# Decayed matrices as the moving operand, two heads in two halves of the columns, and the skip term written into their bank by ScalarE

### Which function is being tuned?

```python
def mamba2(x, ...):                      # d_inner 512, d_state 128, 8 heads of 64
    z, xBC, dt = split(x @ W_in.T)
    xs, Bm, Cm = split(silu(depthwise_causal_conv(xBC, conv_w, conv_b)))
    dt = softplus(dt + dt_bias); A = -exp(A_log)
    y = ssd(xs * dt, dt * A, Bm, Cm)     # chunks of 128 tokens
    y = y + Dskip * xs
    y = y * silu(z)
    y = y * rsqrt(mean(y * y) + EPS) * norm_w
    return y @ W_out.T

def ssd(Xd, Ab, B, C):                   # per chunk c and head h
    Yd = einsum('bcln,bcsn,bhcls,bcshp->bclhp', C, B, exp(segsum(Ab)), Xd)
    ...                                  # states carried from chunk to chunk
    Yo = einsum('bcln,bchpn,bhcl->bclhp', C, states, exp(Acum))
    return Yd + Yo

x = x + mamba2(ln(x), forward) + mamba2(ln(x)[:, ::-1], reverse)[:, ::-1]
x = x + ffn_fp6(ln(x))                   # x and weight quantised in blocks of 32, 256 x 256, + bias
```

### Which lines change?

`diag_m` changes the places of its operands: a head's 64 columns of x times dt become the weights, its decayed matrix of 128 columns the moving operand. The result comes out with channels on the partitions, tokens on the columns: even heads write partitions 0 to 63 of `yt_bank`, odd heads 64 to 127. The skip term is channels first already, so ScalarE writes it, times D, straight into that bank in four pieces (`skip`), and `diag_m` adds on top; `prime_yt` writes the whole bank once with zeros. The `dx` buffer and `diag_t` are gone. ScalarE then takes the bank to SBUF (`take_yt`) and four transposes (`turn_y`) turn it back for `make_y`. The banks of x, of y turned and of the tail are dealt out anew, and all four lists of steps are in a new order.

```diff
--- before.py
+++ after.py
@@ -109,66 +109,67 @@
...
-        turn_ob light_state front_x light_state light_state front_e make_g front_x front_x from_state front_x
-        front_e diag_t to_state diag_m from_state to_state diag_t diag_m front_e from_state front_e diag_t
-        diag_m front_e front_e diag_t to_state diag_m from_state front_x make_g turn_ob front_x from_state
-        front_x diag_t to_state diag_m front_e to_state front_x diag_t from_state diag_m front_e from_state
-        diag_t to_state diag_m turn_u own_rows from_state out_proj diag_t diag_m turn_u turn_u own_rows
-        out_proj own_rows out_proj turn_u own_rows out_proj turn_qd keep_warm ffn keep_warm keep_warm
-        keep_warm turn_qd ffn keep_warm keep_warm turn_qd keep_warm turn_qd ffn ffn""",
+        light_state turn_lx turn_lx project_z light_state light_state front_e light_state front_x make_g
+        light_state front_e prime_yt front_e front_x turn_ob diag_m from_state turn_y to_state diag_m front_x
+        front_e turn_y from_state to_state diag_m front_x front_e front_e from_state keep_warm turn_y to_state
+        diag_m from_state front_x make_g turn_ob front_x turn_y diag_m front_x front_e to_state from_state
+        turn_y diag_m front_x from_state front_e to_state diag_m turn_y to_state from_state own_rows turn_y
+        diag_m turn_u from_state turn_y out_proj turn_u own_rows out_proj turn_u own_rows out_proj turn_u
+        own_rows out_proj turn_qd ffn keep_warm keep_warm keep_warm keep_warm turn_qd ffn keep_warm turn_qd
+        keep_warm turn_qd ffn ffn""",
...
@@ -324,7 +325,7 @@
 
         btl = sb("btl", [P, 2, Q, P])
         bto = sb("bto", [P, 2, Q, P])
-        dx = sb("dx", [P, JI, SEG])
+        yT = sb("yT", [P, 2, DI])
         st = sb("st", [P, 2, 2, DI])
         ssq = sb("ssq", [P, 2])
         ms = sb("ms", [P, 2])
@@ -343,10 +344,11 @@
         turn_bank = lambda i: banks[i % 2]
         proj_bank = lambda i: banks[(2, 3, 4, 6)[i % 4]]
         dt_bank, halo_bank, state_bank, wide_bank = banks[5], banks[7], banks[6], banks[7]
-        x_bank = lambda i: banks[i % 2]
+        light_bank = lambda i: banks[i % 2]
+        x_bank, yt_bank = banks[0], banks[1]
         e_bank = lambda half: banks[2 + half]
         yo_bank, s_bank, yd_bank = banks[4], banks[5], banks[6]
-        tail_bank = lambda i: banks[i % 2]
+        tail_bank = lambda i: banks[(0, 4)[i % 2]]
         ob_bank, g_bank = banks[5], banks[7]
         sum_bank = lambda i: banks[2 + i % 2]
 
@@ -389,7 +391,7 @@
         light_done, state_taken = sem("light_done"), sem("state_taken")
 
         ob_turned, ob_taken, g_made = sem("ob_turned"), sem("ob_taken"), sem("g_made")
-        dx_made, dx_turned = sem("dx_made"), sem("dx_turned")
+        skip_made, yt_primed, yt_ready, yt_taken = sem("skip_made"), sem("yt_primed"), sem("yt_ready"), sem("yt_taken")
         xt_ready, xd_done, xdd_ready = sem("xt_ready"), sem("xd_done"), sem("xdd_ready")
         e_ready, e_taken, m_done = sem("e_ready"), sem("e_taken"), sem("m_done")
         yo_ready, t_done, yd_ready, y_done = sem("yo_ready"), sem("t_done"), sem("yd_ready"), sem("y_done")
@@ -754,9 +756,9 @@
             def turn_lx(i):
                 s, t = divmod(i, Q)
                 pe.wait_ge(cvl_ready, s + 1)
-                take(x_bank(i), lx_taken, i + 1)
+                take(light_bank(i), lx_taken, i + 1)
                 for j in range(JI):
-                    last = pe.transpose(x_bank(i)[:, j * P:(j + 1) * P], light_conv(s)[:, j, t * P:(t + 1) * P], ident)
+                    last = pe.transpose(light_bank(i)[:, j * P:(j + 1) * P], light_conv(s)[:, j, t * P:(t + 1) * P], ident)
                 last.then_inc(lx_turned, 1)
 
             def light_state(i):
@@ -788,9 +790,9 @@
             def front_x(n):
                 cols = slice(chunk(n) * P, (chunk(n) + 1) * P)
                 pe.wait_ge(cvo_ready, direction(n) + 1)
-                take(x_bank(n), xd_done, n + 1)
+                take(x_bank, xd_done, n + 1)
                 for j in range(JI):
-                    last = pe.transpose(x_bank(n)[:, j * P:(j + 1) * P], cvo[:, direction(n), j, cols], ident)
+                    last = pe.transpose(x_bank[:, j * P:(j + 1) * P], cvo[:, direction(n), j, cols], ident)
                 last.then_inc(xt_ready, 1)
 
 
@@ -824,22 +826,29 @@
                 pe.matmul(s_bank[:], bto[:, direction(n), chunk(n), :], xdd[:, i % 2, :],
                           start=True, stop=True).then_inc(s_ready, 1)
 
-            def diag_t(n):
-                cols = slice(chunk(n) * P, (chunk(n) + 1) * P)
-                pe.wait_ge(dx_made, direction(n) + 1)
+            def prime_yt(i):
+
+                after_holder(yt_bank)
+                pe.matmul(yt_bank[:].rearrange("p (t c) -> p t c", t=Q), zeros, wide_zeros,
+                          start=True, stop=True).then_inc(yt_primed, 1)
+
+            def diag_m(n):
+
+                pe.wait_ge(xd_done, n + 1)
+                pe.wait_ge(m_done, n + 1)
+                pe.wait_ge(skip_made, n + 1)
+                take(yt_bank, yt_taken, n + 1)
+                for h in range(HEADS):
+                    j, side = divmod(h, P // HD)
+                    last = pe.matmul(yt_bank[side * HD:(side + 1) * HD, j * P:(j + 1) * P], xd[:, n % 2, h * HD:(h + 1) * HD],
+                                     ee[:, n % 2, h * P:(h + 1) * P], start=False, stop=(h == HEADS - 1), skip_group_check=True)
+                last.then_inc(yt_ready, 1)
+
+            def turn_y(n):
+                pe.wait_ge(yt_taken, n + 1)
                 take(yd_bank, y_done, n + 1)
                 for j in range(JI):
-                    last = pe.matmul(yd_bank[:, j * P:(j + 1) * P], dx[:, j, cols], ident,
-                                     start=(j == 0), stop=False, is_transpose=True, skip_group_check=True)
-                last.then_inc(dx_turned, 1)
-
-            def diag_m(n):
-                pe.wait_ge(xd_done, n + 1)
-                pe.wait_ge(m_done, n + 1)
-                for h in range(HEADS):
-                    last = pe.matmul(yd_bank[:, h * HD:(h + 1) * HD], ee[:, n % 2, h * P:(h + 1) * P],
-                                     xd[:, n % 2, h * HD:(h + 1) * HD],
-                                     start=False, stop=(h == HEADS - 1), skip_group_check=True)
+                    last = pe.transpose(yd_bank[:, j * P:(j + 1) * P], yT[:, n % 2, j * P:(j + 1) * P], ident)
                 last.then_inc(yd_ready, 1)
 
 
@@ -1098,7 +1107,7 @@
                 dve.wait_ge(wl_made, 1)
                 dve.wait_ge(lx_turned, i + 1)
                 need(dve, light_done, i - 1)
-                v.tensor_tensor(heads(xd[:, i % 2, :]), heads(x_bank(i)[:]),
+                v.tensor_tensor(heads(xd[:, i % 2, :]), heads(light_bank(i)[:]),
                                 over_heads(wl[:, i * HEADS:(i + 1) * HEADS]), ALU.mult).then_inc(lx_taken, 1)
 
             def take_state(i):
@@ -1114,9 +1123,9 @@
                 lo = W_LIGHT + direction(n) * W_SEG + chunk(n) * HEADS
                 dve.wait_ge(xt_ready, n + 1)
                 dve.wait_ge(light_done, LIGHT * Q)
-                need(dve, yd_ready, n - 1)
+                need(dve, yt_ready, n - 1)
                 need(dve, xdd_ready, states_before(n - 1) if n > 1 else 0)
-                v.tensor_tensor(heads(xd[:, n % 2, :]), heads(x_bank(n)[:]),
+                v.tensor_tensor(heads(xd[:, n % 2, :]), heads(x_bank[:]),
                                 over_heads(dts[:, lo:lo + HEADS]), ALU.mult).then_inc(xd_done, 1)
 
             def make_m(n):
@@ -1394,17 +1403,26 @@
                 act.wait_ge(ob_turned, d + 1)
                 a.activation(bto[:, d].rearrange("p t n -> p (t n)"), ob_bank[:], ACT.Copy).then_inc(ob_taken, 1)
 
-            def skip(d):
-                act.wait_ge(cvo_ready, d + 1)
-                need(act, dx_turned, d * Q)
+            def skip(n):
+
+                cols = slice(chunk(n) * P, (chunk(n) + 1) * P)
+                act.wait_ge(cvo_ready, direction(n) + 1)
+                act.wait_ge(yt_primed, 1)
+                need(act, yt_taken, n)
                 for j in range(JI):
-                    last = a.activation(dx[:, j, :], cvo[:, d, j, :], ACT.Copy, scale=c("dskip", d * JI + j, 1))
-                last.then_inc(dx_made, 1)
+                    last = a.activation(yt_bank[:, j * P:(j + 1) * P], cvo[:, direction(n), j, cols], ACT.Copy,
+                                        scale=c("dskip", direction(n) * JI + j, 1))
+                last.then_inc(skip_made, 1)
+
+            def take_yt(n):
+                act.wait_ge(yt_ready, n + 1)
+                need(act, yd_ready, n - 1)
+                a.activation(yT[:, n % 2, :], yt_bank[:], ACT.Copy).then_inc(yt_taken, 1)
 
             def decays(n):
                 conv_done(act, convs_through(LIGHT - 1))
                 act.wait_ge(front_made, LIGHT)
-                need(act, yd_ready, n - 1)
```

(87 more changed lines are left out.)

### What did one profiled run look like?

The page is one execution under the profiler, slowest core; times in us unless marked ns, Lnnn a source line. Parts: engine busy times, 40 slices in busy tenths (PEclk is TensorE's granted clock), DMA queues, the critical chain, the costliest instruction groups (busy, mean ns, idle before and its releaser), DMA issues. The chain is left out here.

```text
span 157.7 us, 2654 instructions; the slowest of 8 cores (153.9 to 157.7 us)
## 1 busy us (share of the span) xinstructions
PE 142.3 (90%) x754; PEld 101.6 (64%) x754; DVE 129.6 (82%) x278; ACT 106.1 (67%) x171; POOL 97.3 (62%) x120
## 2 busy tenths in 40 slices
PE   7999399779998598999999998998999999998673
PEld 2459287458785387774576656773877677986441
DVE  0673799999999998965965999998479798999972
ACT  3075579998999999999887970388996523231130
POOL 5113689888955012539836664969999996736432
PEclk9999959999999999999999999999999999999999
DMA  5799940000000000000000000000000000000011
GB/s 121 173 286 338 315 164 2 4 0 2 0 0 2 4 2 0 0 0 0 5 6 5 1 0 0 6 0 2 0 4 0 0 0 4 0 0 2 2 67 67
DMA packets 2894, 6.25 MB, mean 40 GB/s; under 512 B 576, under 2 KB 1344, under 8 KB 2880
## 3 DMA queue, kind: packets, MB, share of 16 engines
q1 hardware_dynamic: 2880, 6.08, 13.0%
HBM read 5.51 MB, written 0.52 MB: 38 GB/s over the span
## 5 line engine op out<-in xcount | busy, mean ns | idle before, releaser
L1541 POOL TENSOR_TENSOR space_o<-space_o,tap 128x512 f32<-128x512 f32 x11 | 14.8, 1354 | 15.2 <-ACT tap L1369 12.3
L630 PE MATMUL bank<-xnh,wih 128*128 128x512 f32 (+1 forms) x50 | 20.1, 401 | 3.8 <-DVE space_o L1072 2.9
L630 PE MATMUL bank<-xnh,wil 128*128 128x512 f32 (+1 forms) x50 | 18.4, 367 | 0.0
L630 PE MATMUL bank<-xnl,wih 128*128 128x512 f32 (+1 forms) x50 | 18.3, 366 | 0.0
L840 PEld LDWEIGHTS bank<-space_x,space_a 128*128 128x128 f32 x128 | 15.3, 192 | 2.7 <-issue 2.6
L1355 ACT ACTIVATE bank<-bank,cb 128x512 f32<-128x512 f32 x21 | 15.6, 755 | 0.2
L840 PE MATMUL bank<-space_x,space_a 128*128 128x64 f32 x128 | 15.3, 273 | 0.0
L630 PEld LDWEIGHTS bank<-xnh,wih 128*128 128x128 f32 x50 | 9.8, 197 | 7.5 <-issue 6.2
L1101 DVE TENSOR_TENSOR space_x<-bank,wl 128x512 f32<-128x512 f32 x12 | 8.0, 688 | 6.3 <-PE bank L768 5.2
L1072 DVE SCALAR_TENSOR_TENSOR bank<-space_a,cb,bank 128x512 f32<-128x512 f32 x18 | 13.1, 747 | 0.1
L768 PE MATMUL bank<-space_x,btl 128*128 128x512 f32 x24 | 11.8, 599 | 0.1
(11 more groups left out here) (215 smaller groups left out, 406.3 us busy)
## 6 DMA issues: line engine op xcount, KB each, us to landing
space_x<-x_light SPq DMA_DIRECT2D x2, 512.0 KB, 10.1
cb<-cblock SPq DMA_DIRECT2D x1, 640.0 KB, 10.8
space_o<-w_in_t SPq DMA_DIRECT2D x1, 520.0 KB, 11.2
space_x<-x_light SPq DMA_DIRECT2D x2, 256.0 KB, 4.2
space_o<-w_in_t SPq DMA_DIRECT2D x1, 512.0 KB, 7.6
xo<-x_own SPq DMA_DIRECT2D x1, 512.0 KB, 11.6
wo<-w_out_t SPq DMA_DIRECT2D x1, 512.0 KB, 9.9
out<-space_a SPq DMA_DIRECT2D x4, 128.0 KB, 1.8
```

The costliest lines, as they stand in the source:

```text
L630: done = pe.matmul(place, left[a](kk), right[b](kk), start=(at == 0), stop=(at == len(pairs) - 1))
L1541: g_.tensor_tensor(conv_of(k), conv_of(k), tap[:, i % 2, :], ALU.add).then_inc(pool_conv_done, 1)
```

### How fast was the old version?

| | before |
|---|---|
| median of 3 runs (lowest to highest) | 159.35 us (158.45 to 159.57) |
| the profiled execution's own time | 159.47 us |
| its span on the slowest core (core 7) | 157.7 us |
| spans of the 8 cores | 153.9 to 157.7 us |
| busy: TensorE, VectorE, ScalarE, GpSimd | 142.3, 129.6, 106.1, 97.3 us |

### Did it help?

Change in run time: +1.9%.

The changed kernel takes 162.18 us (median of 4 runs) against 158.9 us for the kernel before beside it; the ratio is 1.019, 95% interval 1.012 to 1.026. It is slower, by 1 to 3%, where 156.4 us were forecast. One of the four executions was slow (169.94 us, two cores at a mean clock of 0.83) and is not in the ratio; the other three took 161.32, 161.75 and 162.6 us.

A forecast was written before the change was run, and what follows sets the result against it. The prediction took TensorE to bound the own-chunk scan: 5.5 us off it, about 4 let through, less 1 at the end, makes 3 us off 159.35. It forecast 156.4 us, range 153.5 to 160.5.

The forecast's parts named there:

- The new order ahead of the scan moves little: Before 80 us: the reordered steps were to change little, with 21 warm-up matmuls for 25; no size in us given.
- About 4 us of TensorE's saving come through, less 1 at the end: Own-chunk scan: of 5.5 us off TensorE about 4 pass VectorE's slack and longer dependencies; last-chunk latency costs 1: 3 us gained.
- TensorE sets the pace, VectorE has less than 9 us of slack behind it: 80 to 140 us: TensorE, busy 58.85 of 60 us, bounds the stretch; VectorE is busy 51.3.
- 5 to 6 us off TensorE by two halves that overlap: `diag_m` in the own-chunk scan: 15.3 us become 9 to 10, as the column halves mostly overlap.
- ScalarE rises from 37.8 to about 46.5 us and stays inside the stretch: 80 to 140 us: ScalarE loses 5.1 us of multiplies, gains evictions (4.8 us) and small activations (9 us), and still fits.
- The strongest way to the other side: Scan: halves run in turn, TensorE gains 1.5 us of work, plus latency and ScalarE load: 161.5 us; slower by over 1%: 0.16.

### Why was the prediction wrong?

The forecast was 156.4 us, 3 us faster; measured were 162.18 us against 158.9 us, ratio 1.019 (1.012 to 1.026), 3 us slower. Two steps failed. "The new order ahead of the scan moves little" cost 2.1 to 2.5 us, and that is most of the slowdown. "About 4 us of TensorE's saving come through, less 1 at the end" put a gain of 3 us where 0.5 us were lost, and of the distance to the forecast that is the larger part.

**The main cause of the outcome is the new order of steps ahead of the light stage (the one that sums the states of the other segments), not the new matmuls.** With the old lists of steps put back up to 66 us, and everything else as changed, the first matmul of the light stage started at 67.0 us instead of 69.3 and the kernel took 159.48 us, 1.010 of the kernel before (1.003 to 1.017). With the new lists up to 66 us put into the kernel before, which has no new matmul, that matmul started at 69.5 us and the kernel took 161.49 us against 158.25, ratio 1.022 (1.016 to 1.028); 1.1 us of that are five warm-up matmuls that came to stand right ahead of the light stage in this mixture, and some 2.1 us are left for the order. The prediction had said "the new order before 80 us moves little", because both have about as many warm-up matmuls (21 for 25): a count of steps says nothing of whether they wait.

One place where the new order costs time lies between 29 and 35 us. VectorE in the changed kernel, core 3 (start, duration):

```profile
30.22 1.28 DVE L958 TENSOR_SCALAR vs<-mv 128x5 f32<-128x5 f32 x1
31.41 0.74 DVE L1081 SCALAR_TENSOR_TENSOR bank<-space_a,cb,bank 128x512 f32<-128x512 f32 x1
32.07 0.68 DVE L985 TENSOR_TENSOR xnl<-bank,xnh 128x512 fp32r<-128x512 f32 x1
32.67 0.74 DVE L1081 SCALAR_TENSOR_TENSOR bank<-space_a,cb,bank 128x512 f32<-128x512 f32 x1
33.32 0.68 DVE L985 TENSOR_TENSOR xnl<-bank,xnh 128x512 fp32r<-128x512 f32 x1
...
34.26 0.15 DVE L966 SCALAR_TENSOR_TENSOR shift<-mv,rstd 128x5 f32<-128x5 f32 x1
```

and GpSimd in the same kernel and core:

```profile
30.17 1.30 POOL L1559 TENSOR_TENSOR space_b<-space_b,tap 128x512 f32<-128x512 f32 x1
31.57 1.18 POOL L1511 TENSOR_TENSOR rstd<-vs,mhalf 128x5 f32<-128x5 f32 x1
34.51 2.16 POOL L1517 TENSOR_SCALAR space_n<-xo,rstd,shift 128x256 f32<-128x256 f32 x4 [1.76 <-DVE shift L966]
```

The kernel before, core 0, the variance step, the shift and the normalisation:

```profile
30.09 0.24 DVE L949 TENSOR_SCALAR vs<-mv 128x5 f32<-128x5 f32 x1
...
32.34 0.16 DVE L957 SCALAR_TENSOR_TENSOR shift<-mv,rstd 128x5 f32<-128x5 f32 x1
...
32.60 2.17 POOL L1499 TENSOR_SCALAR space_n<-xo,rstd,shift 128x256 f32<-128x256 f32 x4 [0.73 <-DVE shift L957]
```

The new lists put a `tap0_add` of GpSimd beside the variance step, and two taps and two `take_lo` between the variance step and the shift, where the kernel before has one of each. A VectorE operation on five columns took 1.28 us instead of 0.24, beginning 0.05 us after GpSimd's and ending just after it, and the normalisation of the own tiles began 1.9 us late. TensorE's waits from 20 to 40 us on that core of the changed kernel:

```profile
PE bank L632 <- DVE space_b L1081: 2.3, 2, 1.7
PE bank L702 <- DVE xnl L985: 1.8, 1, 1.8
```

In the kernel before TensorE's waits there add up to 1.5 us. TensorE was busy 15.88 of these 20 us, where it had been busy 18.42. The Trainium skill, "SBUF — State Buffer", section "Who interferes with whom", says that VectorE and GpSimd share one pair of ports, that `tensor_scalar` is among the VectorE operations that can take it, and that whoever issues first has it for the whole instruction, while the other is blocked; the 1.28 us operation beside the 1.30 us one agrees. Which of these places in the list makes how much of the 2.3 us was not tried one by one.

**"TensorE sets the pace, VectorE has less than 9 us of slack behind it", from 58.85 and 51.3 us busy of 60: wrong.** Halfway through the scan there is a point up to which VectorE sets the pace. The last convolution tap that it makes for the second direction releases the ScalarE operation (`silu_own`) that this direction's first transposes wait for, and in the 17 us up to that tap VectorE of the changed kernel is busy 17.00 us, TensorE 15.87. The slack was an average over a stretch whose first half has none. From the first matmul of the light stage to the end of that ScalarE operation it takes 41.7 us before and 42.5 us in the changed kernel. With the old lists put back up to 66 us this time is the same 42.5 us with 3.1 us less TensorE, 7.0 less ScalarE or 4.3 less GpSimd, and 41.9 us when one VectorE operation of each chunk is shortened, 0.9 us of it in this part. With four of eight heads left out, 3.1 us less TensorE, and the old lists up to 66 us, the time from the light stage to the end was 87.9 us where it had been 87.8. With 3.8 us more, by heads in an order that makes neighbours write the same half, it was 90.3 for 87.9 in the changed kernel (a single execution). TensorE is close to the limit on one side only: more of it costs, less brings nothing. Its busy share near one did not say that shortening it ends the kernel sooner.

**"5 to 6 us off TensorE by two halves that overlap": right, a little more.** The step went from 15.3 to 8.8 us. With the heads in an order of even, then odd ones, so that six of the seven neighbouring pairs in a chunk write the same half, it took 12.6. The Trainium skill, "TensorEngine Tiling (Array Packing)", section "Theoretical Speedup", gives up to a factor of two for a dimension of 64 or less; 69 ns against 131 ns for a record with full-width weights and 128 columns, a factor of 1.9, agree.

**"ScalarE rises from 37.8 to about 46.5 us and stays inside the stretch": right.** It came to 46.35. With three of four pieces of the skip term left out, 7.0 us less, and the old lists up to 66 us, the light stage to the end stayed at 87.8 us (159.27 us, ratio 1.004, 1.001 to 1.008).

**"About 4 us get through, 1 us is lost at the end": wrong.** From the first matmul of the light stage to the end the kernel before takes 87.3 us, the changed one 87.9. The scan from first to last y did shrink, from 38.9 to 34.1 us, but its first y came 2.4 us later after the start of the light stage and the stretch behind the last y grew from 21.4 to 24.4 us. The shorter scan is no gain: the last y only changed places with the tail's first statistics, which came at 133.9 us, after the last y (132.8), where before the change they came at 130.6, ahead of it (132.9). Counted from the light stage, these statistics came at 64.6 us instead of 63.6, and 23.3 us followed them instead of 23.7. The first part, up to `silu_own`, lost 0.8 us, and VectorE sets its last 17 us, as said above. The second part, from there to the tail's first statistics, took 22.0 us for 21.8; less work on any one of the four engines (3.1 to 7.0 us over the scan) left it at 21.9 to 22.0, more on TensorE made it 23.5. Which chain of steps sets this second part stays open; a search for a new order for the scan alone was not made.

**The strongest way to the other side** was that the halves would run one after the other, 161.5 us. The time came near that by luck: the halves overlap (69 ns a record), and the mechanism did not occur.

### What carries over to other kernels?

When a change comes with a new order of everything, split it: put the old order back up to a stage that the change does not touch, and read when that stage starts. Here it started 2.3 us late, and that was most of the slowdown. Look where such a mixture puts the steps that only one kernel has: five warm-ups moved by it took 1.1 us. Before counting a saving on the busiest engine as time, split the stretch at the steps that release the next part and see which engine is busy without a gap up to each: here VectorE was, in the first half, though TensorE's average was higher. In these fixed lists shorter work became longer waits, and longer work still cost.

### What did the runs show that was not expected?

- Matmuls whose 64-column weights go to alternating halves cost 69 ns a record of 128 columns, those that mostly stay in one half 98 ns, full-width ones 131 ns. So the narrow weights alone saved part of it in this step.
- A VectorE `tensor_scalar` on 128x5 elements took 1.28 us where others of its kind took 0.17 us, beside a GpSimd `tensor_tensor` that had started 0.05 us earlier. The meeting belongs to the list: it came in the kernel before too once it had the changed lists up to 66 us, where the same operation took 1.30 us.

```profile
29.36 1.30 DVE L949 TENSOR_SCALAR vs<-mv 128x5 f32<-128x5 f32 x1
```

- ScalarE wrote the skip term into the bank and matmuls added on top of it, at 309 ns for a piece of 128 columns (9.9 us for 32), half of what 512 columns cost (596 ns).
